# Windowed attention scored in 64-row halves of the array, its side work dealt out anew, and norms computed one and two groups ahead

**Trace summary.** The page is one execution under the profiler, slowest core; times in us unless marked ns, Lnnn a source line. Parts: engine busy times, 40 slices in busy tenths (PEclk is TensorE's granted clock), DMA queues, the critical chain, the costliest instruction groups (busy, mean ns, idle before and its releaser), DMA issues. The chain is left out here.

```text
span 2486.4 us, 49941 instructions
## 1 busy us (share of the span) xinstructions
PE 2142.9 (86%) x15146; PEld 1446.4 (58%) x15146; DVE 1741.1 (70%) x4280; ACT 1272.5 (51%) x2668; POOL 1057.1 (43%) x1578
## 2 busy tenths in 40 slices
PE   3999999999999999999976559999999999996486
PEld 2777878778778788787753323333333333325354
DVE  3666766666666666676646668999998999935375
ACT  1555555555555555555531105676676676771143
POOL 3766666667666666676643311000000000004586
PEclk9999999999999999999976758999999999996599
DMA  4010110110101101111011141211211211003221
GB/s 131 25 47 24 45 46 23 46 41 27 46 23 46 46 23 46 37 31 46 23 61 51 67 69 30 30 19 25 29 19 22 33 19 19 1 1 128 68 62 42
DMA packets 102920, 100.43 MB, mean 40 GB/s; under 512 B 48309, under 2 KB 89144, under 8 KB 102176
## 3 DMA queue, kind: packets, MB, share of 16 engines
q1 hardware_dynamic: 98160, 87.60, 14.2%
q0 software_dynamic: 4656, 11.49, 1.5%
HBM read 48.53 MB, written 50.46 MB: 40 GB/s over the span
## 5 line engine op out<-in xcount | busy, mean ns | idle before, releaser
L1484 DVE TENSOR_REDUCE cmax<-ps_q 128x1 f32<-128x512 f32 x1024 | 640.1, 681 | 71.5 <-PE ps_q L1372 71.2
L1336 ACT ACTIVATE pT<-ps_t 128x1024 f32<-128x1024 f32 x512 | 495.9, 1023 | 291.1 <-PE ps_t L1389 291.1
L479 ACT ACTIVATE pr<-ps_s,nmax 128x320 f32<-128x320 f32 x512 | 265.1, 523 | 415.1 <-DVE nmax L768 414.2
L1372 PE MATMUL ps_q<-ka,qa 62*128 62x512 f32 x1024 | 396.7, 494 | 53.9 <-DMA ka<-parts_dram 26.8
L1372 PEld LDWEIGHTS ps_q<-ka,qa 62*128 62x128 f32 x1024 | 165.3, 191 | 390.5 <-DVE cmax L1484 329.0
L597 POOL TENSOR_SCALAR pr<-pr,prec 128x320 f32<-128x320 f32 x512 | 314.2, 625 | 0.0
L354 PE MATMUL ps_s<-KT,qT 128*128 (+1 forms) x2048 | 307.6, 276 | 0.0
L354 PEld LDWEIGHTS ps_s<-KT,qT 128*128 128x128 f32 x2048 | 282.9, 192 | 19.5 <-issue 13.0
L1304 POOL COPY vg<-v 128x36 f32<-128x36 f32 (+1 forms) x128 | 20.8, 218 | 624.0 <-PE ps_o L1400 623.7
L557 POOL TENSOR_TENSOR spare<-spare 128x1 f32<-128x1 f32 x321 | 104.9, 327 | 418.6 <-DVE prec L773 416.0
L1400 PE MATMUL ps_o<-pT,vg 128*32 128x512 f32 x2048 | 274.3, 608 | 0.5 <-ACT pT L1336 0.3
(11 more groups left out here) (245 smaller groups left out, 3405.2 us busy)
## 6 DMA issues: line engine op xcount, KB each, us to landing
rows_dram<-blank SPq DMA_DIRECT2D x32, 1032.0 KB, 5.6
gV<-gk_dram SPq DMA_DIRECT2D x66, 128.0 KB, 2.9
parts_dram<-part SPq DMA_DIRECT2D x16, 512.0 KB, 3.0
qa<-parts_dram SPq DMA_DIRECT2D x128, 64.0 KB
ka<-parts_dram SPq DMA_DIRECT2D x128, 64.0 KB
w<-in_w SPq DMA_DIRECT2D x2, 2048.0 KB, 10.3
xT<-in_xT SPq DMA_DIRECT2D x34, 64.0 KB, 4.7
b<-in_b SPq DMA_DIRECT2D x1, 2048.0 KB, 17.3
```

What stands on the lines that cost most here:

```text
L479: e = act.activation(pr[:, p % 2, a * KEYS:(a + 1) * KEYS], ps_s[p % 2][:, a, 0:KEYS], ACT.Exp, bias=nmax[:, p % 2, a:a + 1], scale=1.0, a ...
L1336: act.activation(pT[:, step % 2, 2 * k:2 * k + 2, :], ps_t[k][:, :, :], ACT.Exp, scale=SCALE1).then_inc(t_exp, 1)
L1372: pe.matmul(ps_q[bank(s, (kind, c))][:, :], qa[r, hg, a // 2, k * P:(k + 1) * P], ka[r, hg, a // 2, h * 512:(h + 1) * 512], start=True, st ...
L1484: dve.tensor_reduce(cmax[:, a, k, h:h + 1], ps_q[bank(s, (kind, c))][:, :], AX.X, ALU.max, negate=True).then_inc(unit_read, 1)
```

**Old kernel.**

| what | us |
| --- | --- |
| time, median of 3 | 2490.01 |
| time of the profiled execution | 2488.17 |
| its span | 2486.4 |
| busy over the span: PE, DVE, ACT, POOL | 2142.9, 1741.1, 1272.5, 1057.1 |
| first attention, about | 60 to 1290 |
| stage between, about | 1290 to 1430 |
| one group of it, from one turn of x2 (L1032) at 1343.20 to the next at 1357.99 | 14.8 |
| PE's waits for xb (L875) from 1290 to 1440, eight times | 37.0 in all |
| second attention and the rest, about | 1430 to 2486 |

**Computes.**

```python
q = apply_rotary(split_heads(x @ Wq)) * DH ** -0.5      # (64, 1024, 64)
kv = apply_rotary(split_heads(x @ Wkv))
lkv = layernorm(look_around(windows(kv)), lg, lb)       # own window and the one before
gkv = kv.reshape(bh, 64, 16, 64)                        # 64 segments
gkv = layernorm(sum(gkv * softmax(gkv @ Wproj, -2), -2), gg, gb)
sim = concat([q @ gkv.T, q @ lkv.T], -1)                # masked: causal, finished segments
out = softmax(sim) @ concat([gkv, lkv])
x = layernorm(x + out @ Wout + bout)
x = layernorm(x + x @ ternary(weight).T)
q1, k1, v1 = rope(x @ Wq1 + bq1), rope(x @ Wk1 + bk1), x @ Wv1 + bv1
# second attention (16 heads of 8), experts: not touched
```

**Modification.** In the first attention the queries are computed with tokens on the partitions, like the keys, rotated there by VectorE and GpSimd, and turned on TensorE (`query_turn`); ScalarE copies queries and keys from the same PSUM region into `qT` and `KT`, two heads of 64 rows on top of each other. A row of `KT` now holds segments, two window slots, segments again, so that one product of 64 rows by 320 keys makes all scores of a head. The local slots alternate by the parity of the tile. The segment product of the values is written as two of 64 columns. The work for the next tile is dealt to other steps. In the stage between, the first norm is computed two groups ahead and the second one group ahead, with buffers of their own for the statistics, and their parts lie between the rotations of the current group.

```diff
-        def q(n, np_, quad):
...
-            for k in range(4):
-                mm = pe.matmul(ps_r[:, k * P:(k + 1) * P], wqs[:, 4 * quad + k, :], xT[:, np_, :],
-                               start=True, stop=True)
+        def q(n, np_, half):
+            if half == 0:
+                pe.wait_ge(rot_products, 2 * n + 1)
+            else:
+                pe.wait_ge(e0_done, n + 1)
+            pe.matmul(ps_r[:, :], xT[:, np_, :], wq[:, half * 512:half * 512 + 512],
+                      start=True, stop=True).then_inc(q_ready, 1)
...
+        def query_turn(n, j):
+            pe.wait_ge(qr_done, 2 * n + j // 2 + 1)
+            for k in range(2):
+                h = 4 * j + 2 * k
+                mm = pe.transpose(ps_k[:, k * P:(k + 1) * P], qr[:, h:h + 2, :].rearrange("p h d -> p (h d)"),
+                                  ident[:, :])
+            mm.then_inc(turn_ready, 1)
...
         # scores
             for a in range(2):
-                h = 2 * p + a
                 pe.matmul(bank[:, a, 0:KEYS], identb[:, :], masks[...], start=True, stop=False)
-                for k, slot in enumerate(slots):
-                    at = LOCAL[a] + k * P
-                    pe.matmul(bank[:, a, at:at + P], qT[:, par, h, :], KT[:, h, bass.ds(slot * P, P)],
-                              start=False, stop=False)
-        # seg_scores
-                mm = pe.matmul(bank[:, a, GLOB[a]:GLOB[a] + NSEG], qT[:, par, h, :], KG[:, h, :], start=False, stop=True)
+            for a in range(2):
+                rows = slice(DH * a, DH * a + DH)
+                at = (KLOC, 0)[a]
...
+                mm = pe.matmul(bank[:, a, 0:KEYS], qT[rows, par, p, :], KT[rows, p, at:at + KEYS],
+                               start=False, stop=True)
...
         # values
-            pe.matmul(ps_o[:, at:at + P], gV[:, par, p, :], pT[:, 4 * P:5 * P], start=True, stop=False,
-                      skip_group_check=True)
+            for a in range(2):
+                pe.matmul(ps_o[DH * a:DH * a + DH, at:at + P], gV[:, par, p, a * DH:(a + 1) * DH], pT[:, 4 * P:5 * P],
+                          start=True, stop=False, skip_group_check=True)
...
         # ScalarE, each step one of these in place of 16 copies in 4 steps
+        def copy_turn(t, p, own, other):
+            act.wait_ge(turn_ready, 8 * t + p + TURNS + 1)
...
+            act.activation(dst, ps_k.rearrange("p (k t) -> p k t", k=2), ACT.Copy, scale=scale).then_inc(turn_copied, 1)
...
         # GpSimd, new
+        def add_query(n, half):
...
+            pool.tensor_tensor(qr[:, hs, :], rcq[:, hs, :], rsq[:, hs, :], ALU.add).then_inc(qr_done, 1)
...
         # VectorE, instead of q_mult
+        def rotate_query(n, w, half):
...
+            dve.tensor_tensor(rcq[:, hs, :], r, c, ALU.mult)
+            dve.tensor_tensor(rsq[:, hs, 0:h], r[:, :, h:DH], s0, ALU.mult)
+            dve.tensor_tensor(rsq[:, hs, h:DH], r[:, :, 0:h], s1, ALU.mult).then_inc(q_products, 1)
...
                 # GpSimd's steps
                 for p in range(PAIRS):
+                    norm(t, p)
+                    if p == 0:
                         add_halves(n, 0)
+                    elif p == 1:
+                        add_halves(n, 1)
+                        weigh(n)
+                    elif p == 2:
+                        add_query(n, 0)
                     elif p == 3:
+                        deviation(n)
+                    elif p == 4:
                         keep_values(t, par, 1)
                     elif p == 5:
                         gain(n, 0)
+                        add_query(n, 1)
+                    elif p == 6:
+                        seg_deviation(n)
                         gain(n, 1)
...
                 # VectorE's steps
                 for p in range(PAIRS):
+                    maxima(t, p)
+                    if p == 0:
+                        rotate(n, w, 0)
+                    elif p == 1:
+                        rotate(n, w, 1)
+                    elif p == 2:
+                        mark = own.done(stats(n, 1))
+                        if not is_first(t):
+                            residual(t - 1)
+                        logits(n)
+                    elif p == 4:
+                        seg_shift(n, own)
+                    elif p == 5:
+                        seg_weights(n)
+                        normalise(n, 0, own)
+                    elif p == 6:
+                        seg_variance(n, own)
                     elif p == 7:
+                        seg_keys(n, own)
                     recips(t, p)
+                    if p == 0:
+                        add_bias(t, 1)
+                        rotate_query(n, w, 0)
+                    elif p == 1:
                         stats(n, 0)
                     elif p == 2:
                         variance(n, own, mark)
                     elif p == 4:
+                        rotate_query(n, w, 1)
+                        seg_probs(n, own)
                     elif p == 5:
+                        normalise(n, 1, own)
+                    elif p == 6:
                         add_bias(n, 0)
                     elif p == 7:
+                        copy_segments(n, n % WIN)
...
 # between the attentions, TensorE
+        def group(g, left=2):
             pe.wait_ge(x2T_done, g + 1)
...
-            if not last:
-                front(g + 1)
+            if left:
+                turn_x2(g + 1)
+            if left > 1:
+                front(g + 2)
 # VectorE
+        def group(g, left=2):
+            rotated(g, 0)
+            if left:
+                second_stats(g + 1, own)
+            rotated(g, 1)
+            if left:
+                second_apply(g + 1)
+            values(g)
+            if left > 1:
+                first_stats(g + 2, own)
+            low(g)
+            if left > 1:
+                first_apply(g + 2)
+            if left:
                 keep(g + 1)
```

More of the change, by code:

```diff
@@ L32 @@
 LOCAL = (0, NSEG)
-RING = 3
+KROW = 2 * P + 2 * NSEG
+KLOC = NSEG
+KSEG = (NSEG + 2 * P, 0)
+TURNS = 3
 E, F = 8, 512
@@ L316, in keys_turn @@
         def keys_turn(n, j):
[L318 to L321, removed]
+            pe.wait_ge(vst_done, 2 * n + j // 2 + 1)
             for k in range(2):
@@ L338, in out_proj, with scores @@
             mm.then_inc(proj_ready, 1)
[L340 to L343, removed]
+        def scores(t, par, p, w):
             if p >= 2 or not is_first(t):
@@ L403, in _ @@
         kv(0, 0, 0)
+        q(0, 0, 0)
         kv(0, 0, 1)
-        for quad in range(4):
-            q(0, 0, quad)
+        for p in (5, 6):
+            side_turn(-1, p)
         logit_turn(0)
+        q(0, 0, 1)
         pk_turn(0)
         seg_sums(0)
-        keys_turn(0, 0)
-        keys_turn(0, 1)
+        side_turn(-1, 7)
         seg_turn(0)
-        pe.wait_ge(zeroed, 8)
+        pe.wait_ge(zeroed, 7)
         pe.wait_ge(late, ALL_LATE)
@@ L500, in seg_exp @@
             act.activation(e1[:, :], e0[:, :], ACT.Exp).then_inc(e1_done, 1)
[L502 to L513, removed]
+        def copy_turn(t, p, own, other):
+            act.wait_ge(turn_ready, 8 * t + p + TURNS + 1)
+            if p in (1, 4):
+                j = {1: 4, 4: 6}[p]
+                dst, scale = qT[:, own, j:j + 2, :], DH ** -0.5
+            elif p in (5, 6):
+                dst, scale = qT[:, other, 2 * p - 10:2 * p - 8, :], DH ** -0.5
+            elif p in (0, 2, 3):
+                j = 2 * max(p, 1)
+                dst, scale = KT[:, j:j + 2, KLOC + own * P:KLOC + own * P + P], 1.0
+            else:
+                dst, scale = KT[:, 0:2, KLOC + other * P:KLOC + other * P + P], 1.0
+            act.activation(dst, ps_k.rearrange("p (k t) -> p k t", k=2), ACT.Copy, scale=scale).then_inc(turn_copied, 1)
+        act.wait_ge(zeroed, 4)
+        for p in (5, 6):
+            copy_turn(-1, p, 1, 0)
         seg_exp(0)
-        copy_keys(0, 0, 0)
-        copy_keys(0, 0, 1)
+        for p in range(7, 8):
+            copy_turn(-1, p, 1, 0)
         def two_tiles(i):
@@ L567, in add_halves @@
             pool.tensor_tensor(kvr[:, hs, :], rc[:, hs, :], rs[:, hs, :], ALU.add).then_inc(kvr_done, 1)
+        def add_query(n, half):
+            pool.wait_ge(q_products, 2 * n + half + 1)
+            if not is_first(n):
+                pool.wait_ge(turn_ready, 8 * n - 6 if half == 0 else 8 * n)
+            hs = heads(half)
+            pool.tensor_tensor(qr[:, hs, :], rcq[:, hs, :], rsq[:, hs, :], ALU.add).then_inc(qr_done, 1)
         def weigh(n):
@@ L694, in normalise @@
                 dve.wait_ge(vn_done, 2 * n)
-            own.wait(own.done(dve.tensor_tensor(dif[:, :, :], kvr[:, :, :],
-                                                sm[:, 2, :].unsqueeze(2).to_broadcast([P, H0, DH]), ALU.subtract)))
-            dve.tensor_tensor(cen[:, :, :], dif[:, :, :], sm[:, 7, :].unsqueeze(2).to_broadcast([P, H0, DH]),
+            hs = heads(half)
```

(163 more changed lines are left out.)

278 lines of the change are left out of this document (129 added, 149 removed).

**Estimate beforehand.** TensorE was taken to bound the first attention, falling from 36 to about 30 us a tile; a tile of 32.5 to 33 us saves 5.5 us, times 32 is 176 us, the stage between nothing: 2312 us, 8 in 10 between 2255 and 2385.

**After the run.** The kernel now needs 1.9% more time.

The changed kernel takes 2537.06 us (2535.08 to 2540.16), the kernel before 2490.23 us beside it: a ratio of 1.0189, 95% interval 1.0172 to 1.0207. It is slower by 47 us, where 2312 us was forecast.

The account below looks back on a forecast made before the run.

Parts of the forecast that it names:

- TensorE sets the pace and its work falls from 36 to 30 us a tile: First attention: TensorE, busy 186.36 of 200 us, sets the pace; its work falls from 36 to about 30 us a tile.
- two row-half products pair as column halves do, 0.5 to 0.6 us a step: First attention's scores: two 320-key products on 64 rows each pair, about 1.1 us against 1.6; saves 4.5 us a tile.
- the queries give back 1.3 us a tile: First attention's queries: 32 passes per tile become two 512-wide products and eight transposes, about 1.3 us less.
- GpSimd and VectorE come close but do not bind, so a tile takes 32.5 to 33 us: First attention: GpSimd at 27.5 us, VectorE about 26 a tile; a tile takes 32.5 to 33 us, 5.5 saved.
- one chain of 3.8 us for a pair of heads: First attention: scores over maximum, exponential and scaling to the turn, near 3.8 us, so not all is gained.
- GpSimd's added work costs its own time only: First attention: GpSimd gains two sums of 1.27 us, going from 25 to 27.5 us a tile.
- the clock might fall in new gaps, as the way to 2510 us: Part of the strongest opposing case: TensorE's granted clock falls in the new gaps; 2510 us, slower given 0.03.
- its three conditions: For 2510 us: halves do not pair, VectorE's and GpSimd's uneven steps set 4.8 us a step, TensorE's clock falls.
- The other two conditions: For 2510 us: halves do not pair; VectorE's and GpSimd's uneven steps set a step of 4.8 us.
- the stage between gives nothing, 15 us a group against 14.8: Between the attentions: norms ahead remove a wait, but a product stands behind VectorE's work; 15 us a group against 14.8.
- The norms ahead: Between the attentions: computing norms ahead removes the wait for the second norm; no separate size given.

**Why the prediction was wrong.**

The forecast was 2312 us (2255 to 2385), faster with a chance of 0.95; measured were 2537.06 us against 2490.23. The main cause is the turn from one tile to the next in the first attention. The last thing that a tile makes for the next one is its segment keys. The change put their turn and copy ahead of the first scores of the next tile, and put two GpSimd sums where they hold up the chain to them. TensorE then stood idle for 2.04 us a tile and worked for 5.3 us, on the mean, at a granted clock of 0.50. With only those two sums moved to the end of the last step the kernel took 2443.96 us, 93 us less than the changed one and below the kernel before. The second cause is the order of the stage between the attentions: with the old stage put back the changed kernel took 2516.04 us, 21 less.

- **That TensorE sets the pace and its work falls from 36 to 30 us a tile.** Right in kind, and nearly in size. TensorE's busy time fell from 186 to 164 us in 200. With the sums moved and two products added whose result nothing reads (filler), it was busy 31.3 us a tile at full clock, of which 1.0 was the filler. The six inner steps of a tile went from 28.4 to 25.6 us.
- **That two row-half products pair as column halves do, 0.5 to 0.6 us a step.** Right, a little high. From the masks of a pair of heads to the next work TensorE took 1.56 us before and 1.10 us after, 0.46 us a step, 3.7 us a tile, where 4.5 was counted. The rows quoted for it were misread: eight passes in 0.42 us against four in 0.55 is 0.38 of the time a pass, not half, and at 0.55 for four passes of 128 columns a product of 320 columns in two passes would take 0.69 us, not 0.55. The lengths of such merged rows hold a tail; by the starts of the rows behind them four passes took 0.46 us.
- **That the queries give back 1.3 us a tile.** Too much. Four query products took 0.89 us each, 3.6 us; now two take 0.97 us each and four pairs of turns 0.27 us each, 3.0 us. That is 0.5 us.
- **That GpSimd and VectorE come close but do not bind, so a tile takes 32.5 to 33 us.** This is the step that failed. It added up each engine's work and one chain of 3.8 us for a pair of heads. It left out the other chain, once a tile: segment sums, their deviation on GpSimd, keys, turn, copy, scores. From step 7 to the next step 1 this took 13.8 us on the mean where it had taken 10.0. The gain of 2.8 us in the inner steps was given back with 3.8 us, and a tile took 39.4 us, not 33.
- **That GpSimd's added work costs its own time only,** as the sum has it (two sums of 1.27 us). Wrong. Beside GpSimd's query sum a VectorE sum of 0.69 us took 1.64 us, and beside its gain a 64-column scaling of 0.31 us took 1.24 us; the query sum also stood ahead of the segment deviation in GpSimd's queue. With the two sums elsewhere the VectorE instructions averaged 0.68 and 0.32 us, the deviation came 0.94 us sooner behind the reduction that it follows, and TensorE's wait was 1.11 us.
- **That the clock might fall in new gaps, as the way to 2510 us.** That was the right rival in one of its three conditions, and with 0.03 for slower it had far too small a chance. With four filler products in the gap the clock stayed at 1.00 and the kernel took 2476.12 us, 61 less. The Trainium skill, page TensorE: Matmul & The Clock Gate, section What's actually happening, says that the clock follows how busy the array has been; by that rule the filler had to help, and it did. The other two conditions did not hold: the halves do pair, and the inner steps got shorter.
- **That the stage between gives nothing, 15 us a group against 14.8.** Wrong in both halves of its reasoning. The norms ahead were to remove the wait for the second norm; it fell only from 37.0 to 30.3 us. And the first norm's product behind VectorE's work and in front of the next group's products was named, but not as a ring in which TensorE and VectorE wait for each other: it cost TensorE 37.7 us of waits, and a group took 18.6 us. The forecast shows no working for its 15. Moving that product behind two of the next group's gave 2515.53 us and 15.3 us a group, the length of the kernel before.

A later theory fell too: that the scores' need for the segment keys is the whole of the loss. With those keys left out of the scores the kernel took 2503.77 us, not 2380. TensorE then waited for ScalarE's copy of the new tile's own keys and for the copy of the segment keys out of PSUM, and behind six of ten turns the clock still fell.

What stays open: of the 225 us between the forecast and the result, the sums moved and the filler together give back 122 (2415.01 us), and the old stage between 21. About 82 us are left, an estimate from these times, or 2.5 us a tile: with the two cures a tile took 35.5 us, not 33. Its trace has waits of up to 0.9 us for scaled probabilities and the segment weights and 1.0 us for the outputs' copy in every tile; none of them was tried. A kernel with these two cures and the product moved in the stage between was not run. Of the 93 us for the two sums, what falls to the stretched VectorE instructions and what to the query sum's place in GpSimd's queue was not separated: TensorE's wait for the keys shrank by 0.93 us, just as much as the scaling did, and the rest came from the waits just ahead of it and from the clock. Moving only one of the two sums would tell more. What decides whether the clock falls behind one and the same wait stays open too.

**What to carry to other kernels.**

When a change shortens the steady steps of a pipeline, list the chains that close once per outer iteration and ask which wait each now ends, and on which engine's queue; here 2.8 us gained inside were lost with 3.8 us at the turn. Count a VectorE sum or scaling from SBUF to SBUF that begins just behind a GpSimd sum as lasting until that one ends (a reduction beside it kept its time here), and keep GpSimd's bulk sums away from short VectorE chains that TensorE waits for, in time and in GpSimd's own queue. When a wait can't be removed, look at the granted clock behind it before counting only its length: filler products there can be worth more than they cost.

**What was not expected of the hardware.**

The same wait had different consequences. In the kernel before, a wait of 1.42 us behind four fully busy microseconds left the granted clock at 1.00 behind eight of eleven turns and was followed by 3.4 us at 0.50 behind the other three, with the same products ahead. With the sums moved, a wait of 1.11 us with smaller gaps around it was followed by such a fall behind two turns of three. In the changed kernel the fall behind a wait of 2.04 us lasted 3.4 us at one turn and 6.8 us at the next. So neither the length of the gap nor the work ahead of it told alone, and only filler products kept the clock up behind every turn from 400 to 800 us. A scaling of only 64 columns on VectorE lost 0.93 us to a GpSimd instruction that had begun 0.07 us earlier.
